# Graph attention edge stage: exponent weights copied first, rows weighted in two halves

**Profile.** One profiled execution on the slowest core, in us unless ns is written; L12 is line 12 of the kernel. 1 busy time (PEld: TensorE's weight loads), 2 busy tenths in 40 slices (PEclk: granted clock), 3 DMA queues, 4 the chain that ended last, 5 costly groups with the idle time before them and its releaser, 6 DMA issues. The chain is left out here.

```text
span 4644.8 us, 68383 instructions
## 1 busy us (share of the span) xinstructions
PE 3043.4 (66%) x14965; PEld 2162.0 (47%) x14966; DVE 2845.7 (61%) x4909; ACT 1423.9 (31%) x3833; POOL 2344.8 (50%) x2672
## 2 busy tenths in 40 slices
PE   4789999999994468996000000000758889999988
PEld 2345555555552255554000000000636569999976
DVE  5879999999983753226344444443234338888842
ACT  1523333333330032222000000000243138888841
POOL 1377777777753700000677777776710543333354
PEclk9989999999996758998555555555866999999999
DMA  4767777777764500001566666665403148788853
GB/s 126 253 184 221 225 221 221 225 221 222 224 194 146 158 20 0 0 0 48 174 208 209 207 206 210 208 207 187 119 20 149 66 137 238 237 237 237 237 159 104
DMA packets 542423, 774.29 MB, mean 167 GB/s; under 512 B 66644, under 2 KB 439661, under 8 KB 542363
## 3 DMA queue, kind: packets, MB, share of 16 engines
q1 hardware_dynamic: 437003, 472.20, 31.6%
q0 software_dynamic: 105360, 301.40, 22.3%
HBM read 486.33 MB, written 287.05 MB: 167 GB/s over the span
## 5 line engine op out<-in xcount | busy, mean ns | idle before, releaser
L829 POOL DMA_INDIRECT xl<-xl_tab,gather_index x832 | 836.2, 1005 | 300.4 <-issue 196.3
L1563 POOL DMA_INDIRECT mb<-xp_tab,max_gather_index x784 | 750.5, 957 | 240.5 <-issue 221.1
L1606 PE MATMUL ft<-ident,last_max 128*128 128x128 f32 x2 | 0.7, 432 | 1006.1 <-PEq L1532 1006.1
L799 PE MATMUL segment_sum<-xl,same 128*128 128x260 f32 x1664 | 479.6, 412 | 53.7 <-ACT state L861 41.9
L1606 PEld LDWEIGHTS ft<-ident,last_max 128*128 128x128 f32 x2 | 0.3, 202 | 1006.5 <-issue 1006.5
L768 PE MATMUL zp<-xl,ident 128*128 128x512 f32 x832 | 439.7, 610 | 18.2 <-DVE q L915 10.3
L2221 PE MATMUL eh<-xt,ew_split 128*128 128x256 f32 x2736 | 397.9, 281 | 8.3 <-DVE xt L2297 8.3
L2335 POOL CAST ew_split<-ew_raw 128x256 fp32r<-128x256 f32 x458 | 211.7, 463 | 374.3 <-DVE ew_split L2293 225.3
L2206 PE MATMUL ey<-ew_split,eh_split 128*128 128x256 f32 x2736 | 395.0, 280 | 0.2 <-DVE eh_split L2311 0.2
L771 PE MATMUL zp<-xr_hi,onehot 128*128 x832 | 385.0, 485 | 0.0
L1585 DVE SCALAR_TENSOR_TENSOR mb<-mb,keep 128x256 f32<-128x256 f32 x672 | 326.5, 486 | 90.2
(11 more groups left out here) (435 smaller groups left out, 6453.4 us busy)
## 6 DMA issues: line engine op xcount, KB each, us to landing
soft_tab<-state SPq DMA_DIRECT2D x208, 528.0 KB
max_tab<-mb SPq DMA_DIRECT2D x112, 896.0 KB
ew_raw<-in_L_ffn_W1p SPq DMA_DIRECT2D x228, 256.0 KB, 4.9
ew_raw<-in_L_ffn_W2p SPq DMA_DIRECT2D x114, 256.0 KB, 5.0
ew_raw<-in_L_ffn_W2p SPq DMA_DIRECT2D x57, 512.0 KB, 6.3
dlb<-dl_tab SPq DMA_DIRECT2D x104, 256.0 KB, 4.4
slot_x<-slot_zeros SPq DMA_DIRECT2D x19, 768.0 KB, 19.9
xs<-slot_x SPq DMA_DIRECT2D x57, 256.0 KB, 3.9
```

The source lines that it names most:

```text
L799: nc.tensor.matmul(ob[t % 2][:, 0:XW], same[:, t, :], xl[:, k, t, :], start=True, stop=True).then_inc(s_o, 1)
L829: pool.indirect_dma_start(xl[:, k, t, :], None, xl_tab, bass.IndirectOffsetOnAxis(ix[:, k, t:t + 1], 0)).then_inc(s_row[k][t // HS], 16)
L1563: pool.indirect_dma_start(mb[:, b, t, :], None, xp_tab, bass.IndirectOffsetOnAxis(ix[:, b, t:t + 1], 0)).then_inc(s_mrow[b], 16)
```

**Starting point.**

- time, median of 3: 4644.37 us (4642.67 to 4645.29)
- the profiled execution's own time: 4646.41 us
- its span in the profile: 4644.8 us
- mean granted TensorE clock: 0.813
- busy over the span: TensorE 66%, VectorE 61%, GpSimd 50%, ScalarE 31%
- busy in the edge stage, 200 us from 500 us on: TensorE 191.74, VectorE 186.16, GpSimd 148.26, ScalarE 67.67 us
- granted clock and DMA share there: 1.00 and 0.75

**Task.**

```python
x_l = (x @ W_l + b_l).reshape(N, H, C)          # N = 6250, H = 4, C = 64
x_r = (x @ W_r + b_r).reshape(N, H, C)
e = jax.nn.leaky_relu(x_l[src] + x_r[dst], NEG_SLOPE)
logits = jnp.einsum('ehc,hc->eh', e, att)
m = jax.ops.segment_max(logits, dst, num_segments=N)
a = jnp.exp(logits - m[dst])
denom = jax.ops.segment_sum(a, dst, num_segments=N)
alpha = a / denom[dst]
out = jax.ops.segment_sum(alpha[:, :, None] * x_l[src], dst, num_segments=N)
```

**Change tried.** ScalarE copies the weights into the rows as soon as they are turned back, and waits for the weighting only ahead of the state copies. VectorE waits for that copy and weights the rows by two instructions of four tiles each. TensorE waits for the first half ahead of tile 0 and for the second ahead of tile 4.

```diff
@@ TensorE
                     pe.wait_ge(s_same, c + 1)
-                    pe.wait_ge(s_y, c + 1)
                     pe.wait_ge(s_ac, c * 3 + 2)
                     for t in range(TS):
+                        if t % HS == 0:
+                            pe.wait_ge(s_y, c * 2 + t // HS + 1)
                         pe.wait_ge(s_evo, c * 8 + t + 2)
                         nc.tensor.matmul(ob[t % 2][:, 0:XW], same[:, t, :], xl[:, k, t, :], start=True, stop=True).then_inc(s_o, 1)
@@ ScalarE
-                    act.wait_ge(s_y, c + 1)
+                    act.wait_ge(s_tk, c + 1)
                     nc.scalar.activation(xl[:, k, :, F:XW], tk[:, 0:TS * H].rearrange("p (t h) -> p t h", h=H), ACT.Copy).then_inc(s_ac, 1)
+                    act.wait_ge(s_y, c * 2 + 2)
                     for h in range(2):
                         act.wait_ge(s_st[h], 16 * (c + 1))
@@ VectorE
-                    dve.wait_ge(s_tk, c + 1)
-                    num = xl[:, k, :, 0:F].rearrange("p t (h c) -> p t h c", h=H)
-                    nc.vector.tensor_tensor(num, num, tk[:, 0:TS * H].rearrange("p (t h) -> p t h", h=H).unsqueeze(3).broadcast_to([P, TS, H, C]),
-                                            ALU.mult).then_inc(s_y, 1)
+                    dve.wait_ge(s_ac, c * 3 + 2)
+                    for h in range(2):
+                        num = xl[:, k, h * HS:(h + 1) * HS, 0:F].rearrange("p t (h c) -> p t h c", h=H)
+                        wgt = tk[:, h * HS * H:(h + 1) * HS * H].rearrange("p (t h) -> p t h", h=H)
+                        nc.vector.tensor_tensor(num, num, wgt.unsqueeze(3).broadcast_to([P, HS, H, C]), ALU.mult).then_inc(s_y, 1)
```

**After the run.** The edit saved 1.1% of the run time.

The changed kernel took 4590.02 us, median of 4 (4589.24 to 4590.80), against 4643.52 us: a ratio of 0.9885 (95% interval 0.9868 to 0.9902), 53.5 us less.

A forecast was written before the change was run, and what follows sets the result against it. VectorE was to bound: 10.9 - 0.41 = 10.5 us a chunk, about 10.6 with the split. A gain of about 0.3 us in each of 104 chunks, 31 us, gave 4614 us, between 4603 and 4634.

The forecast's parts named there:

- The main cause: Ahead of the edge stage's segment sum: it needs only the first half of the weighting, ready some 1.1 us sooner.
- a ring: In each edge-stage chunk, TensorE (0.46 us idle) and VectorE (0.41 us) wait for each other; the change opens this loop.
- the price of the wait: VectorE's wait for products before a one-hot: 0.41 us a chunk; without it VectorE needs 10.5 us.
- The split: Weighting as two VectorE instructions over 1024 elements instead of one over 2048: estimated 0.08 to 0.15 us more a chunk.
- the copy: ScalarE's copy between weighting and segment sum: moving it ahead takes 0.2 us and its hand-over off the path.
- who bounds afterwards: In an edge-stage chunk after the change, VectorE becomes the bound at about 10.6 us.
- the 10.45 that the idle row gave: TensorE's own work in an edge-stage chunk: 10.9 less 0.46 us idle ahead of the segment sum.
- the rival priced at 4655 us: ScalarE's late evictions stall the third tile, the loop stays as long, the split adds 0.1 us a chunk; slower 0.05.

**Why the gain was larger than forecast.**

**The main cause, and it was forecast.** The time comes from the segment sum's start on the first four tiles. With the wait for the whole weighting put back, and copy and halves left as changed, the kernel took 4640.47 us, against 4590.02 with the early start and 4643.52 before. Before, TensorE and VectorE held each other up in a ring: products, one-hot, weighting, copy, segment sum, products. After, the segment sum starts 0.450 us on average before the weighting's end, between 0.28 and 0.79, and the first half is ready 1.13 us before that end, so TensorE's first tile waits for VectorE in no chunk, and VectorE's one-hots not for the products.

**The step that failed: the price of the wait.** The prediction took VectorE's wait for its idle row, 22.8 us in 55 chunks or 0.41 us, and so gave VectorE 10.5 us of own work a chunk. Measured from start to start, against the same instructions where they wait for nothing, the wait cost 0.587 us. One chunk before and one after, from the mask to the first one-hot:

```profile
717.44 1.23 DVE L981 TENSOR_TENSOR same<-dlb,dl_s 128x1024 f32<-128x1024 bf16 x1
...
719.18 0.55 DVE L933 TENSOR_SCALAR onehot<-dlb,node 128x512 fp32r<-128x512 bf16 x1 [0.52 <-PE zp L773]
```

```profile
705.86 1.23 DVE L983 TENSOR_TENSOR same<-dlb,dl_s 128x1024 f32<-128x1024 bf16 x1
...
707.01 0.48 DVE L935 TENSOR_SCALAR onehot<-dlb,node 128x512 fp32r<-128x512 bf16 x1
```

The idle time shown is 0.52 us, but the starts lie 1.74 us apart with the wait and 1.15 without it. In the mean mask to one-hot fell from 1.663 to 1.143 us, or 0.520. The idle time is 0.427 us of that (the 22.8 us leave out every fourth chunk, whose gap was 0.05 to 0.12 us; the row's total of 23.9 has it). An instruction that waits for nothing starts 0.083 us before the recorded end of the mask in front of it, and that overlap is lost to a wait. The mask itself ran 0.009 us longer. The Trainium skill, page "Perfetto Trace Analysis", section "DVE / Act Engine Instruction", says that a reported duration ends with the acknowledged write and that the next instruction may begin its reads before that; the 0.083 us of overlap agree.

The first one-hot, where it had waited, ran longer, and the weighting came 0.039 us later (0.435 against 0.396). The rest, 0.028 us, lies ahead of the second one-hot. It waited for the products too, as in this chunk before:

```profile
708.71 2.28 DVE L987 TENSOR_TENSOR xl<-xl,turned 128x2048 f32<-128x2048 f32 x1
...
710.66 0.28 PE L773 MATMUL zp<-xr_lo,onehot 128*128 x1
...
710.97 0.49 DVE L933 TENSOR_SCALAR onehot<-dlb,node 128x512 fp32r<-128x512 bf16 x1
```

It starts 0.03 us after the products end (710.94) and 2.26 us after the weighting's start. With a second pair of one-hot buffers, where it need not wait, and the weighting still whole, the two starts lay 2.198 us apart in the mean, against 2.226 before. No idle time shows it, for the weighting ends later still, at 710.99.

**The split was priced too high.** The forecast used 0.1 us a chunk out of an estimated 0.08 to 0.15. Weighting to second one-hot took 2.262 us in halves, against 2.198 whole where the one-hot does not wait: the cut cost 0.064 us. The growth from 2.226 in the kernel before is only 0.036, because a wait of 0.028 went at the same time. Two more cuts, into quarters, cost 0.064 us each. The Trainium skill, page "Vector Engine (DVE) Microarchitecture Reference", section 5.2, gives about 75 ns for each instruction after overlap. By it an estimate of the split would be 0.075 us; the runs show 0.064 us for each cut.

**The sum again.** 0.587 for the wait less 0.064 for the split are 0.523 us; the start-to-start times of the chunk give 0.501, as the other links grew by 0.022 in the mean. The forecast had 0.41 less 0.1. The two errors, 0.18 and 0.04 us, make 0.21 us, less the 0.022 some 0.19: 20 us in 104 chunks, of the 22.5 us between the 31 forecast and the 53.5 measured. The rest is what the forecast lost by rounding 0.31 to 0.3, and 1.4 us outside this sum.

**Wrong, but without weight: the copy.** The prediction said that the copy ahead of the weighting takes 0.2 us and its hand-over off the path. With that part alone the kernel took 4642.25 us, ratio 0.9998 (0.9988 to 1.0007). TensorE started 0.347 us after VectorE's end without the copy in between and 0.365 with it: as far as these times show, the copy had run beside TensorE's own hand-over from the weighting. With TensorE's wait for the weighting placed behind the copy's, the same kernel's hand-over fell to 0.241 us, and it gained 10.0 us. The moved copy is still a part of the change: with the copy behind the first half, ScalarE would read the weights' PSUM bank while VectorE reads it for the second. That form was not tried. The Trainium skill, page "PSUM — Partial Sum Buffer", section "PSUM bank collisions raise a hardware error", says that the hardware does not order such accesses; no run here shows it.

**Right: who bounds afterwards.** VectorE, as forecast: with two more instructions in the weighting, and nothing else changed, the kernel took 4601.80 us, 11.8 us more, about the 0.101 us a chunk by which VectorE's round grew. TensorE is close behind it: chunks of its timeline without a wait took 10.29 us, not the 10.45 that the idle row gave. Here too the row fell short: a waiting segment sum started 0.34 us after the end of the matmul in front of it, one that does not wait 0.16 us before it, a difference of 0.50 us where the row gave 0.46. And the eight tiles of a segment sum took 4.59 us there, 4.69 before.

**Right: the rival priced at 4655 us did not come.** In it ScalarE's evictions, which still wait for the whole weighting, hold up the third tile by as much as the first two gain. TensorE lost only 5.3 us to them in 58 chunks, 14 times, once in each loop turn.

**Not the only way.** With a second pair of one-hot buffers, the weighting whole and the copy behind it, the kernel took 4612.49 us. That opens the ring at the one-hot, but VectorE then waits 10.6 us in 57 chunks for the turned logits, and TensorE still for the weighting and the copy in some. The early start has more slack: it takes 0.3 to 0.8 us out of the 1.1.

**To carry to other kernels.**

Price a wait by the time from start to start, in a chunk with it and one without, not by the idle row: in this ring the wait cost 0.59 us where the row said 0.41. Price a split the same way, against a kernel in which the instruction behind it does not wait: against the kernel before it would have seemed to cost 0.036 us, and it cost 0.064. When two engines wait for each other in turn, let the consumer start on a part of the producer's result; moving a short step of a third engine off the path pays only if no other hand-over runs beside it, and the two must be read as alternatives, not as a sum. After such a change ask which ring is the next: one with little slack gives part of the gain back as a new wait.

**What the runs showed of the hardware.**

- VectorE to TensorE, from the recorded end of the weighting to the first matmul: with the copy moved ahead and the weighting whole, 0.347 us with a satisfied wait placed behind the late one and 0.241 us with the late one last; with halves that were both awaited it was 0.23 us in three chunks of four although the satisfied wait stood behind. VectorE to ScalarE took 0.034 us for the copy in the kernel before, and ScalarE's copy to TensorE about 0.13 us (0.365 - 0.034 - 0.198 for the copy).
- VectorE's pause at the turn of the loop, 0.32 us at L917 once in four chunks, was hidden in the kernel before: from weighting to weighting all chunks took 10.85 to 10.95 us, and the gap ahead of the one-hot shrank from over 0.5 to 0.05 to 0.12 us in every fourth. After, the chunks take 10.25, 10.25, 10.70 and 10.37 us in turn, and the pause is paid for.
